# Four blocks of a decoder kernel joined into one, with each stage's first tile prepared in the stage before it

## The chip, the cores and the metric

The kernel runs on one core of a Trainium2 chip. The metric is the device time of one execution in microseconds (us); three runs of the kernel before are shown, and their median counts. The engines are named as in the profile: PE (matmul), PEld (its weight loads), DVE (VectorE), ACT (ScalarE), POOL (GpSimd) and SP (SyncE, which here only issues DMAs). "Queue" of an engine (SPq, POOLq) is its instruction stream, which runs in order.

## The reference, cut to what matters

`x` holds 4 x 1024 tokens of width 512, the context 4 x 64 keys. Four residual stages follow one another:

```
x = x + tanh(g_xattn[0]) * attention0(layernorm(x), ctx)              # 16 heads of 32, causal mask
x = x + tanh(g_ffn[0])   * mlp0(layernorm(x))                          # shared MLP + one of 2 routed experts
x = x + tanh(g_xattn[1]) * attention1(layernorm(x), ctx)              # 16 heads, biases
x = x + tanh(g_ffn[1])   * (layernorm(layernorm(x)) * ln_g + ln_b)      # 1/sqrt(variance + 1e-5) in both

mlp0:  top1 = argmax(softmax(x @ gate_w.T));  masked_e = x where top1 == e, else 0
       routing = sum_e(relu(masked_e @ w1[e] + b1[e]) @ w2[e] + b2[e])
       shared  = relu(x @ sw1 + sb1) @ sw2 + sb2                       # 512 -> 2048 -> 512
```

The fourth stage is written in the reference as a routed attention over a first axis of 4 with `cap = 4 // 16 = 0` chosen tokens, so nothing is added in it and its closing layernorm is what remains.

The kernel works out each token's MLP twice: with the shared weights, and with those of its own expert. What the other expert adds for a token is a constant row (`fallback`), as masked tokens enter as zeros. The fourth stage runs inside the second attention, on each finished tile.

## The kernel before, in words

All matrix products are made of three matmuls over two fp32r halves of each operand (`product3`, L78 to L80): a high half written by ACT and a low half, the difference, written by DVE or POOL. A tile is 512 tokens, in four groups of 128 rows; there are 8 tiles. Tokens of a tile are loaded, normalised (statistics on DVE, `rstd` by a power on POOL, `shift` on DVE, the scaling on ACT), and turned (16 PE transposes) before they are multiplied.

`program` (L1332) runs five parts, each with its own memory, semaphores and `nc.Block()`. A block ends when every engine has finished and has met the others; then its semaphores are cleared, all engines meet again, and the next block starts with nothing loaded.

- `context`: keys and values of both attentions.
- `attention(0)`: PE's order is written out by hand. An opening (turn tile 0, its queries, turn tile 1, four score groups) is followed by 8 steps of 24 uses of four PSUM banks (`FULL_STEP`). Step u does the values and output of tile u, the scores of tile u+1, and turns tile u+2. Step 6 has no tile to turn (`NO_XT_STEP`), step 7 only turns probabilities, multiplies by the values and makes the four outputs (`LAST_STEP`). The raw weights Wq and Wo are loaded into the two buffers of `res`, so the residual rows of tiles 0 and 1, and behind them on SP's queue the load of tile 2, wait for `w_ready` (L376, L377, L382).
- `mlp(False)`, here the shared part (tiles named `ms_`): all 16 weight chunks (128 hidden columns each, 512.5 KB) are loaded and split once, in the first tile, through a ring of 2 stage buffers, by ACT (L1090) and POOL (L1018, L1019), and stay. Per chunk j PE does `up(s, j+1)` (12 matmuls), then `down(s, j)` (12 matmuls); ACT applies the relu twice (L1117), DVE makes the low half (L1237). `gate_scores` on DVE scores the two experts (L1149). In the last tile `places` makes the permuted list of tokens, POOL scatters it to DRAM with 32 indirect DMAs (L1062), and `fall_rows` makes the fallback rows.
- `mlp(True)`, the routed part (`mr_`): 9 tiles (the last of 256 rows) of tokens gathered by POOL's indirect DMAs (L997) from the list; weights of the tile's expert are loaded anew for every tile through a ring of 4; rows are scattered back (L1005).
- `attention(1)`: as the first, with a closing layernorm on POOL, ACT and DVE, whose three rows (`ln_g`, `ln_b`, bias) are loaded at the start.

The parts of each `mlp` block that the steps below speak of:

```
turn(0)                                  # PE, before the loop over tiles (L1305)
def body(s, more):
    up(s, 0)
    for j in range(CH):
        if j + 1 < CH: up(s, j + 1)
        if j == CH - 2 and more: turn(s + 1, (0, 1))
        ...
        down(s, j)
```

## Time and profile before

| | |
|---|---|
| three runs | 2417.15, 2419.30, 2422.62 us; median 2419.3 us |
| the profiled execution: span | 2419.3 us |
| what lies around the span | the profiled execution's span is the median run's time: nothing is added |
| PE busy | 2198.9 us (91%), 10308 matmuls |
| DVE, ACT, POOL busy | 1084.3, 908.7, 880.9 us (45%, 38%, 36%) |
| mean granted TensorE clock | 0.959 |

How to read it: PE's matmuls are pipelined and their ends are modelled, so its busy time is no measure of its peak. PEclk 1.0 is TensorE at 2.4 GHz, 0.5 at 1.2 GHz. In a timeline row, the bracket is the engine's idle time before the row and what released it. "Issue to landing" of a DMA runs from its instruction to its last semaphore update.

By blocks, the span divides as follows (read from the start of each block's first instruction): context to 42.8 us, first attention to 418.5, shared part to 1186.5, routed part to 2016.3, second attention to 2419.3.

### The profile page before, as it was taken

What the parts mean: (1) busy time and instruction counts of PE and PEld (TensorE: products, weight loads), DVE (VectorE), ACT (ScalarE), POOL (GpSimd) and SP (SyncE); (2) the same over time, 40 slices, a digit from 0 to 9 for tenths busy, and PEclk for the clock granted to TensorE, in tenths of its full rate; (3) what the DMA queues carried; (4) which work ended last, traced back from release to release, by engine and by line L of the source; (5) the groups of instructions that cost most, each with busy time, mean ns of one, the idle gap of its engine ahead of it and who ended that gap; (6) DMA issues with size and microseconds to landing.
All of it is one profiled execution on the core that took longest, in us unless ns stands there. A gap on an engine that the chain in (4) does not pass through costs nothing. (4 is left out here: it accounts for less than half of the span.)

```text
span 2419.3 us, 28779 instructions
## 1 busy us (share of the span) xinstructions
PE 2198.9 (91%) x10308; PEld 1808.3 (75%) x10308; DVE 1084.3 (45%) x1695; ACT 908.7 (38%) x1344; POOL 880.9 (36%) x778
## 2 busy tenths in 40 slices
PE   4799997799999999999599999999999984798995
PEld 4688886588888888887478888788888873677884
DVE  4687875432332332332122232332332133888885
ACT  3344442432222222222244444444444443345452
POOL 1122221420000000005165665665565561367675
PEclk8899999799999999999799999999999997999998
DMA  7122131411201101101243443443443433111311
GB/s 251 54 79 75 57 113 54 163 46 60 70 6 63 69 5 65 69 3 59 79 144 101 140 142 102 145 143 97 150 143 96 140 122 118 57 57 66 104 40 70
DMA packets 113139, 218.74 MB, mean 90 GB/s; under 512 B 36888, under 2 KB 37417, under 8 KB 112812
## 3 DMA queue, kind: packets, MB, share of 16 engines
q1 hardware_dynamic: 103884, 191.04, 24.3%
q0 software_dynamic: 9184, 26.76, 3.2%
q8 instruction: 44, 0.72, 0.1%
q14 instruction: 27, 0.22, 0.0%
HBM read 177.89 MB, written 39.88 MB: 90 GB/s over the span
## 5 line engine op out<-in xcount | busy, mean ns | idle before, releaser
L1237 DVE TENSOR_TENSOR mr_h<-mr_hidden,mr_h 128x512 fp32r<-128x512 f32 (+1 forms) x144 | 150.7, 1047 | 532.5 <-ACT mr_h L1117 532.5
L1019 POOL TENSOR_TENSOR mr_w<-mr_stage,mr_w 128x1024 fp32r<-128x1024 f32 x144 | 316.5, 2198 | 0.0
L1237 DVE TENSOR_TENSOR ms_h<-ms_hidden,ms_h 128x512 fp32r<-128x512 f32 x128 | 88.7, 694 | 485.2 <-ACT ms_h L1117 485.2
L1117 ACT ACTIVATE ms_hidden<-ms_hid,ms_b 128x512 f32<-128x512 f32 x128 | 88.0, 688 | 503.2 <-PE ms_hid L80 503.2
L1117 ACT ACTIVATE mr_hidden<-mr_hid,mr_b 128x512 f32<-128x512 f32 (+1 forms) x144 | 95.6, 664 | 420.4 <-PE mr_hid L80 420.4
L425 POOL TENSOR_TENSOR a_prob<-a_prob,a_inv 128x1024 f32<-128x1024 f32 x64 | 125.9, 1969 | 290.2 <-DVE a_inv L611 290.2
L78 PE MATMUL mr_out<-mr_w,mr_h 128*128 128x512 f32 x544 | 218.3, 401 | 9.0 <-DVE mr_h L1237 9.0
L78 PE MATMUL mr_hid<-mr_xt,mr_w 128*128 128x512 f32 (+1 forms) x576 | 221.4, 384 | 1.5 <-DVE mr_xt L1159 1.5
L80 PE MATMUL mr_hid<-mr_xt,mr_w 128*128 128x512 f32 (+1 forms) x576 | 220.9, 384 | 0.0
L79 PE MATMUL mr_hid<-mr_xt,mr_w 128*128 128x512 f32 (+1 forms) x576 | 220.9, 383 | 0.0
L79 PE MATMUL mr_out<-mr_w,mr_h 128*128 128x512 f32 x544 | 215.6, 396 | 0.0
L80 PE MATMUL mr_out<-mr_w,mr_h 128*128 128x512 f32 x544 | 215.4, 396 | 0.0
L78 PE MATMUL ms_out<-ms_w,ms_h 128*128 128x512 f32 x512 | 204.7, 400 | 5.0 <-DVE ms_h L1237 5.0
L78 PE MATMUL ms_hid<-ms_xt,ms_w 128*128 128x512 f32 x512 | 202.7, 396 | 1.5 <-DVE ms_xt L1159 1.5
L79 PE MATMUL ms_out<-ms_w,ms_h 128*128 128x512 f32 x512 | 203.3, 397 | 0.0
L80 PE MATMUL ms_out<-ms_w,ms_h 128*128 128x512 f32 x512 | 203.2, 397 | 0.0
L80 PE MATMUL ms_hid<-ms_xt,ms_w 128*128 128x512 f32 x512 | 202.4, 395 | 0.0
L79 PE MATMUL ms_hid<-ms_xt,ms_w 128*128 128x512 f32 x512 | 202.3, 395 | 0.0
L1011 POOL TENSOR_TENSOR ms_rstd<-ms_mean_var,ms_eps 128x4 f32<-128x4 f32 x8 | 1.6, 199 | 523.8 <-DVE ms_mean_var L1135 523.8
L1090 ACT ACTIVATE mr_w<-mr_stage 128x1024 fp32r<-128x1024 f32 x144 | 152.8, 1062 | 27.6 <-DMA mr_stage<-w_all 27.6
L1018 POOL TENSOR_TENSOR mr_b<-mr_stage,mr_zero 128x1 f32<-128x1 f32 x144 | 42.8, 297 | 294.8 <-ACT mr_w L1090 293.7
L78 PEld LDWEIGHTS mr_out<-mr_w,mr_h 128*128 128x128 f32 x544 | 102.6, 189 | 36.3 <-DVE mr_h L1237 13.2
(213 smaller groups left out, 4935.7 us busy)
## 6 DMA issues: line engine op xcount, KB each, us to landing
mr_stage<-w_all SPq DMA_DIRECT2D x144, 512.5 KB, 3.6
a_x<-x SPq DMA_DIRECT2D x16, 1024.0 KB, 5.6
a_res<-x SPq DMA_DIRECT2D x16, 1024.0 KB, 6.6
ms_other<-w_all SPq DMA_DIRECT2D x32, 256.5 KB, 5.9
ms_stage<-w_all SPq DMA_DIRECT2D x16, 512.5 KB, 3.6
ms_x<-x SPq DMA_DIRECT2D x8, 1024.0 KB, 8.1
ms_res<-x SPq DMA_DIRECT2D x8, 1024.0 KB, 5.6
x1s<-ms_res SPq DMA_DIRECT2D x8, 1024.0 KB, 4.3
```

The lines of the kernel that those rows point to most:

```text
L78: pe.matmul(out, w[0], x[1], start=start, stop=False)
L79: pe.matmul(out, w[0], x[0], start=False, stop=False)
L80: return pe.matmul(out, w[1], x[0], start=False, stop=stop)
L425: pool.tensor_tensor(prob[:, par, i], prob[:, par, i], inv[:, i, :].unsqueeze(2).to_broadcast([P, HEADS, KEYS]), ALU.mult).then_inc(prob_r ...
L1011: pool.tensor_tensor(rstd[:, :], mean_var[:, :, 1], eps[:, :], ALU.add).then_inc(rstd_done, 1)
L1018: pool.tensor_tensor(b1[:, j:j + 1], stage[:, j % RING, 2 * D:WCOL], zero[:, 0:1], ALU.add)
L1019: pool.tensor_tensor(w_hl[:, 1, j], stage[:, j % RING, 0:2 * D], w_hl[:, 0, j].bitcast(F32), ALU.subtract).then_inc(w_ready, 1)
L1090: act.activation(w_hl[:, 0, j], stage[:, j % RING, 0:2 * D], ACT.Copy).then_inc(w_split, 1)
L1117: last = act.activation(dst, hid_bank[j % 2][:, 0:n], ACT.Relu, bias=b1[:, j:j + 1])
L1237: dve.tensor_tensor(h_hl[:, j % 2, 1, 0:n], hidden[:, j % 2, 0:n], h_hl[:, j % 2, 0, 0:n].bitcast(F32), ALU.subtract).then_inc(hid_ready, 1)
```

## The change

`context` keeps its own block. The four other parts become functions that hand back one stream per engine, and `program` calls them one after the other inside a single block, with one set of semaphores, one map of SBUF (`everything`, with fixed places such as `X_AT`) and one of PSUM (the score banks of the attention are the `hid` and `turn` banks of the MLP). The barriers and semaphore clears between the parts are gone; dependences between parts are waits on each other's semaphores. Constants (`ident`, `mask`, ...) and the gates are made and loaded once.

What is moved:

- **Attention, raw weights** go to a buffer of their own (`raw`, in the MLP's stage buffers) instead of `res`. The residual loads of tiles 0 and 1 wait for nothing; in the second attention the three rows (`rows`) share memory with `raw` and are loaded only when `w_ready` is 2, and DVE waits for them (`rows_in`).
- **First attention, step 6** becomes a full step: its `x` load is tile 0 of the MLP, out of the first attention's own output, normalised and turned there into `xt`. SP also issues the first two weight chunks and the gate rows in it.
- **Shared part**: no `turn(0)`; PE starts with `up(0, 0)`. ACT and POOL split chunks 0 and 1 behind their last work of the attention; SP issues chunk 2 behind the attention's last stores. Chunk slots of 8 KB alias the attention's memory. In the first tile one group's `gate_scores` follows each of chunks 0 to 3; for later tiles one group follows each of chunks 12 to 15 of the tile before (all four stood at chunk 13).
- **Last shared tile**: `places` follows chunk 1 (was 2), the list is scattered from chunk 0 on, SP reads expert and start back, gathers the first routed tile in it, and loads four routed chunks; statistics at chunk 11, `shift` at 12, scaling at 13, three splits at 13 to 15, the turn at 14 and 15.
- **Second attention**: raw weights are loaded when the last routed chunk is split, ACT makes `wq`'s high half when three pieces of the last tile are done, POOL clears `kbd` and `vbd` before the last two scatters; SP issues `x` when all scatters have landed.

```diff
-    attention(nc, 0, x, x1, wq[0], wo[0], bq[0], gates, k_dram[0], v_dram[0], None)
-    mlp(nc, False, x1, x1, x1s, w_all, gates, gate_w, mlp_rows, order, experts, starts, fallback)
-    mlp(nc, True, x1, x1s, x2, w_all, gates, None, None, order, experts, starts, fallback)
-    attention(nc, 1, x2, out, wq[1], wo[1], bq[1], gates, k_dram[1], v_dram[1], rows1)
+    with ExitStack() as ctx:
+        core = Core(nc, ctx, gates)
+        ctx.callback(core.clear)
+        a0 = attention(core, 0, x, x1, wq[0], wo[0], bq[0], k_dram[0], v_dram[0], None)
+        ml = mlp(core, x1, x1s, x2, w_all, gate_w, mlp_rows, order, experts, starts, fallback)
+        a1 = attention(core, 1, x2, out, wq[1], wo[1], bq[1], k_dram[1], v_dram[1], rows1)
+        block = ctx.enter_context(nc.Block())
...
+        @block.scalar
+        def _(act):
+            a0.scalar(act)
+            ml.scalar(act, a0)
+            act.wait_ge(ml.piece_done, ml.ALL_PIECES - CH + 3)
+            a1.scalar(act)
...
 # attention, SP
+    def sync(sp, mlp):
         if final:
+            sp.wait_ge(mlp.w_ready, mlp.ALL_CHUNKS)
+            sp.dma_start(raw[:, 0], wq.rearrange("(k p) n -> p k n", p=P)).then_inc(w_in[0], 16)
+            sp.dma_start(raw[:, 1], wo.rearrange("(k p) n -> p k n", p=P)).then_inc(w_in[1], 16)
+            sp.dma_start(bias_q[:, :], bq).then_inc(small_in, 16)
+            sp.wait_ge(mlp.scattered_out, mlp.ALL_SCATTERED)
             sp.dma_start(x[:, 0], xv[0]).then_inc(x_loaded[0], 16)
             sp.dma_start(x[:, 1], xv[1]).then_inc(x_loaded[1], 16)
             sp.wait_ge(cleared, 2)
             load_k(sp, 0)
             load_v(sp, 0)
...
-            for t in range(2):
-                sp.wait_ge(w_ready, t + 1)
-                sp.dma_start(res[:, t], xv[t]).then_inc(res_loaded[t], 16)
+        for t in range(2):
+            sp.dma_start(res[:, t], xv[t]).then_inc(res_loaded[t], 16)
+        if final:
+            sp.wait_ge(w_ready, 2)
+            for r in range(3):
+                sp.dma_start(rows[:, r, :], row_dram[r:r + 1, :].to_broadcast([P, D])).then_inc(rows_in, 16)
...
+                if s.beyond:
+                    sp.wait_ge(stored, 16 * (s.u - 1))
+                    sp.dma_start(x[:, s.par], ov[0]).then_inc(x_loaded[s.par], 16)
...
+            if s.beyond:
+                sp.wait_ge(w_ready, 2)
+                mlp.first_loads(sp)
...
-            step(Step(NT - 2, 0, NT // 2 - 1, use, hi, NO_XT_STEP, True, False, True))
+        step(Step(NT - 2, 0, NT // 2 - 1, use, hi, PENULT, True, not final, True, not final))
+    PENULT = NO_XT_STEP if final else FULL_STEP
...
 # mlp, SP, first shared tile and last shared tile
+                if is_at(s, 0):
+                    for j in range(2, CH):
+                        sp.wait_ge(w_ready, j - 1)
+                        sp.dma_start(stage[:, j % 2, 0:WCOL], w_all[0][j]).then_inc(shared_in[j % 2], 16)
+                        if j == 4:
+                            shared_loads(0)
+                        if j == 7:
+                            next_x(0)
...
+        def first_routed():
+            sp.wait_ge(chain, PLANNED)
+            sp.dma_start(experts, expert_i[:, :]).then_inc(facts_out, 16)
+            sp.dma_start(starts, start_i[:, :]).then_inc(facts_out, 16)
+            sp.wait_ge(facts_out, 32)
+            e = tile_expert(NT)
+            rows = list_rows(tile_start(NT), NT)
+            sp.wait_ge(scattered, 16 * GROUPS)
+            sp.dma_start(x_list[:, :], rows).then_inc(x_list_in, 16)
+            sp.wait_ge(fall_terms, 4 * NT)
+            for j in range(RING):
+                sp.dma_start(stage[:, j, 0:WCOL], w_all[e + 1][j]).then_inc(routed_in[j], 16)
...
 # mlp, POOL
+                if is_at(s, NT - 1) and j == 0:
+                    first_lists()
+                if is_at(s, NT - 1) and j == 1:
+                    pool.wait_ge(turn_full, KC * (NT - 1))
+                    pool.wait_ge(scored, SUB * NT)
+                    gather(x, x_list, x_list_in, x1, x_gathered, NT)
...
+        pool.wait_ge(piece_done, ALL_PIECES - CH + 9)
+        clear_pairs(pool)
+        for g in range(groups(LAST)):
+            scatter(LAST, g, 2 + 2 * SUB + g)
...
 # mlp, DVE
+                if more and j == (11 if is_at(s, NT - 1) else 8):
+                    norm_stats(s + 1, to_routed)
+                if more and j == (12 if is_at(s, NT - 1) else 10):
+                    norm_shift(s + 1)
...
+                if is_at(s, 0) and j < SUB:
+                    gate_scores(0, j)
+                if not to_routed and j >= CH - SUB:
+                    gate_scores(s + 1, j - (CH - SUB))
...
 # mlp, ACT, before its loop over tiles
-            split(0, 0)
-            norm(0)
...
+        for j in range(AHEAD):
+            split(0, j, False)
...
 # mlp, PE
-            turn(0)
...
+                if j == CH - 2 and more:
+                    if is_at(s, NT - 1):
+                        pe.wait_ge(fall_row, 2)
+                    turn(s + 1, (0, 1))
```

## Rows read from the trace of the kernel before

**Rows 1.** first line of the profile page

```profile
span 2419.3 us, 28779 instructions
```

**Rows 2.** busy time in four stretches: us, engines (instructions), granted clock, DMA

```profile
core 0: us, PE busy (x) PEld busy (x) DVE busy (x) ACT busy (x) POOL busy (x), PEclk, DMA share, GB/s
...
111.80:115.30 3.50, 3.50 (x9) 2.72 (x10) 3.33 (x11) 1.08 (x2) 0.23 (x2) 0.51 0.02 5
...
451.02:456.60 5.58, 5.58 (x13) 4.41 (x14) 0.54 (x1) 0.00 (x0) 0.00 (x0) 0.50 0.93 308
...
713.50:804.20 90.70, 90.70 (x401) 73.79 (x400) 27.64 (x56) 25.11 (x40) 1.21 (x2) 1.00 0.13 46
...
1212.10:1217.80 5.70, 5.70 (x14) 4.44 (x15) 0.00 (x0) 1.23 (x3) 4.24 (x4) 0.50 0.42 122
```

**Rows 3.** timeline of the matmul engine: start, us, instruction, idle before, releaser

```profile
109.80 0.66 PE L772 MATMUL a_bank<-a_ident,a_prob 128*128 128x128 f32 x4 [2.78 <-DVE a_qt L617]
...
165.10 1.06 PE L719 MATMUL a_bank<-a_ident,a_x 128*128 128x128 f32 x8 [1.48 <-ACT a_x L505]
...
431.94 1.94 PE L1276 MATMUL ms_turn<-ms_ident,ms_x 128*128 128x128 f32 x8 [17.29 <-ACT ms_x L1076]
...
451.02 0.79 PE L78 MATMUL ms_out<-ms_w,ms_h 128*128 128x512 f32 x1 [5.00 <-DVE ms_h L1237]
...
713.53 1.03 PE L1276 MATMUL ms_turn<-ms_ident,ms_x 128*128 128x128 f32 x8
...
1206.04 1.94 PE L1276 MATMUL mr_turn<-mr_ident,mr_x 128*128 128x128 f32 x8 [27.75 <-ACT mr_x L1076]
...
2031.95 3.65 PE L719 MATMUL a_bank<-a_ident,a_x 128*128 128x128 f32 x16 [30.54 <-ACT a_x L505]
...
2081.40 0.66 PE L772 MATMUL a_bank<-a_ident,a_prob 128*128 128x128 f32 x4 [1.91 <-DVE a_qt L617]
```

**Rows 4.** around the first shared tile: timeline, costliest groups, DMA issues

```profile
407.38 8.42 SPq L406 DMA_DIRECT2D x<-a_res  x4
...
438.49 2.88 DVE L1149 CUSTOM_DVE_ANT_0 ms_product<-ms_x,ms_gate_rows 128x512 f32<-128x512 f32 x1
...
L1019 POOL TENSOR_TENSOR mr_w<-mr_stage,mr_w 128x1024 fp32r<-128x1024 f32 x144 | 316.5, 2198 | 0.0
...
L1117 ACT ACTIVATE ms_hidden<-ms_hid,ms_b 128x512 f32<-128x512 f32 x128 | 88.0, 688 | 503.2 <-PE ms_hid L80 503.2
...
L1090 ACT ACTIVATE mr_w<-mr_stage 128x1024 fp32r<-128x1024 f32 x144 | 152.8, 1062 | 27.6 <-DMA mr_stage<-w_all 27.6
...
ms_stage<-w_all SPq DMA_DIRECT2D x16, 512.5 KB, 3.6
```

**Rows 5.** last shared tile and first routed gather: timeline of DVE and POOL

```profile
1091.33 0.69 DVE L1237 TENSOR_TENSOR ms_h<-ms_hidden,ms_h 128x512 fp32r<-128x512 f32 x1 [2.05 <-ACT ms_h L1117]
...
1100.06 1.21 POOL L1062 DMA_INDIRECT order<-ms_token,ms_place  x1 [60.49 <-DVE ms_first_f L1205]
...
1140.77 0.96 POOL L1062 DMA_INDIRECT order<-ms_token,ms_place  x1 [0.30 <-issue]
...
1151.79 0.69 DVE L1237 TENSOR_TENSOR ms_h<-ms_hidden,ms_h 128x512 fp32r<-128x512 f32 x1 [5.64 <-ACT ms_h L1117]
...
1198.39 2.47 DVE L1130 BATCH_NORM_STATS2 mr_stats<-mr_x 128x6 f32<-128x512 f32 x4 [17.26 <-DMA mr_x<-x,mr_x_list]
```

**Rows 6.** end of the routed block by its line; start of the second attention

```profile
L819 POOLq DRAIN  x2: 8397/15785/23173, 1125.8 to 2007.1; - x2
...
2016.29 0.40 SPq L363 DMA_DIRECT2D a_x<-x  x1
...
2026.48 2.29 DVE L565 TENSOR_TENSOR a_wq<-a_res,a_wq 128x2048 fp32r<-128x2048 f32 x1 [1.69 <-ACT a_wq L499]
```

**Rows 7.** openings of the two attentions: timeline of DVE and of SP's queue

```profile
108.40 0.69 DVE L577 BATCH_NORM_STATS2 a_stats<-a_x 128x6 f32<-128x512 f32 x1 [8.00 <-DMA a_x<-x]
...
2072.13 0.51 SPq L382 DMA_DIRECT2D a_x<-x  x1
```

1908 lines of the change are left out of this document (984 added, 924 removed).

## The prediction

> **What bounds the kernel now.** I read the page's first line [rows 1], then cut the span at the block ends, then listed PE's idle time with what ended it, and last read the other engines around each long idle. Nothing lies around the span: 2419.3 us is both the profiled execution and the median of the runs, so the sum is made against it.
>
> Inside the MLP tiles PE is the bound and has nothing to give: a steady shared tile is 90.70 us busy in 90.70 us at clock 1.00, 401 matmuls, so 0.226 us each [rows 2]. Its long idles stand at the block ends: 17.29, 27.75 and 30.54 us [rows 3], each released by ACT's normalisation of the next stage's first tile. Around them there is more that isn't idle and is still lost. PE's last matmul before the first of them ended at 431.94 - 17.29 = 414.65, before the second at 1206.04 - 27.75 = 1178.29, before the third at 2031.95 - 30.54 = 2001.41 [rows 3]. After each, PE turned a tile with nothing beside it, and ran at 1.2 GHz (clock 0.50) for a while: 13 matmuls in 5.58 us, 14 in 5.70 us [rows 2], 0.407 us each against 0.226.
>
> **The change, part by part.**
>
> *Attention, steady steps; MLP, steady tiles; the key and value part.* Same instructions in the same order, except that `gate_scores` stands one group at a time. PE has no idle time there now, so I cost this at nothing. Constants made first delay the `kbd` loads by about 1.3 us, under the load of `x`, the split of `wq` and the first queries: nothing.
>
> *Opening of the first attention.* The load of tile 2 now waits behind `w_ready` 2 on SP's queue, because the residual buffers hold raw weights. DVE sat 8.00 us on it, with the low half of query 1 queued behind [rows 7], and PE waited 2.78 us for that half [rows 3]. After the change the load goes out some 35 us sooner and has landed long before. The clock was at 0.51 in 111.80 to 115.30, right behind this idle [rows 2]: 3.50 us that lose 3.50 x (1 - 0.226/0.407) = 1.6 us. Gain 2.8 + 1.6 = 4.4 us; bounds 2.8 and 5.5 (another half microsecond of idle stands behind it).
>
> *First attention to shared part.* Before, from 414.65 to 456.60, PE got 24 up matmuls and 13 more done: 41.95 us. At full clock they take 37 x 0.226 = 8.4 us. What else stays:
>
> - The turn moves into step 6. Sixteen transposes are two groups of 1.03 us [rows 3], 2.1 us; a steady step also idles 1.48 us before its turn for ACT's scaling [rows 3]. So 2.1 to 3.6 us; step 6 without it was about 2.5 us shorter than its neighbours, which I take.
> - A new wait. Chunks 0 and 1 are split while PE makes the four outputs, but chunk 2 is behind the last store on SP's queue, which was issued by 407.38 + 8.42 = 415.80 [rows 4]. It lands 3.6 us later (419.4), ACT splits it and chunk 3, which landed meanwhile, in 2 x 1.06, then runs two relus of 0.69 [rows 4]; DVE adds 0.69 [rows 5]: 423.7. PE starts `up(0, 0)` at 414.65, ends `up(0, 1)` 24 x 0.226 = 5.4 us later at 420.1, and waits 3.6 us in `down(0, 0)`. If SP or ACT were not in order, this would be nothing.
> - The clock. The 5.00 us idle before 451.02 [rows 3] was followed by clock 0.50, which cost 5.58 - 13 x 0.226 = 2.6 us [rows 2]. I take that for the 3.6 us wait too; bounds 0 and 2.6.
> - Later in the tile, chunk 5 is issued behind 2 MB of `res` and `other`, and chunk 8 behind the next `x`, which waits for the gate scores. I find PE's need for the relus behind them 0 to 5 us away and take 0.5 us.
>
> Gain 41.95 - 8.4 - 2.5 - 3.6 - 2.6 - 0.5 = 24.3 us; bounds 18 and 28.
>
> The Trainium skill (SBUF — State Buffer, section Who interferes with whom) says that a DVE instruction with two SBUF inputs and a GpSimd instruction that reads SBUF exclude one another for the whole instruction. The trace agrees: one gate product took 2.88 us beside a POOL split of 2.2 to 2.4 us [rows 4], four times what it takes alone. By that rule the new places of the splits and the gate scores could cost; in the sum they cost what the 0.5 us above holds, and the rival on the first shared tile prices the rest.
>
> *Shared to routed part.* Before, from 1178.29 to 1217.80, 39.5 us, PE did a turn and 14 matmuls. After, the 14 take 3.2 us at full clock and the turn 2.1 us inside tile 7. Is anything new on the path? DVE must have the first routed tile's statistics before the low half of chunk 11. `places` comes one chunk sooner: from the low half of chunk 1 at 1091.33 it takes 0.7 + 2.2 us to the place list, so the scatter starts near 1094.5 instead of 1100.06 [rows 5]. The 32 indirect DMAs took 1100.06 to 1141.7 [rows 5], so they end at 1136.2 and land by 1138.3. The list load adds about 2 us; expert and start are read meanwhile. The gather took 8.8 us from POOL's start at 1189.6 to the statistics at 1198.39 [rows 5], so `x` lands at about 1149.2. DVE's chunk 11 came at 1151.79 [rows 5]; statistics and means (3.0 us) end at 1152.2 and the low half at 1152.9. PE needs it after `up(12)` at about 1156: 3 us to spare. Stores, scatter back and residual gather keep their cover. Gain 39.5 - 3.2 - 2.1 = 34.2 us; bounds 24 and 36.
>
> *Routed part to second attention.* This wait can't go away: `x2` must be scattered first. The last scatter had landed when POOL's drain began at 2007.1; the drain took 8.4 us (the shortest of two at that line) and SP issued `x` only at 2016.29 [rows 6]. Now SP waits for the scatters alone: 9.2 us. DVE then idled 1.69 us for `wq`, with `shift` queued behind its low half (2.29 us) [rows 6]; `wq` now comes early and that goes: 1.6 us. The rest of the chain, with the low half still in it, stays, and so does the low clock behind the idle. Against it: `rows` are now issued after `w_ready` 2, where the load of `x` went out at 2072.13 [rows 7]. Three issues take 2.0 us and the last lands some 2.5 us later; DVE stands in front of it with query 0's low half queued behind. But PE was held until 2081.40 by the same DVE waiting for tile 2 [rows 3], whose load now shares no queue with a residual load. So 0 to 4 us, taken as 2, between the ends. Gain 9.2 + 1.6 - 2 = 8.8 us; bounds 5 and 12.
>
> *End.* The closing chain is as before.
>
> Sum: 4.4 + 24.3 + 34.2 + 8.8 = 71.7 us, so 2347.6 us. I say 2348.
>
> **The rivals.**
>
> *The first routed gather is late.* SP's chain in tile 7 (facts out, reads, list) or POOL's 32 scatters run longer than in the trace. [...] For it: seven steps in a row, none of them seen under load; against it: all but two have a row. 2352 to 2362.
>
> *The first shared tile starves.* Chunk 5 or chunk 8 comes after ACT's turn, and every relu is queued behind a split on ACT. The ring of 2 takes 3.6 + 1.06 + 2.35 us a slot, less than two chunks of PE (11 us), so it recovers after each disturbance, but each can cost 2 to 5 us with the clock behind. 4 to 12 us more: 2352 to 2360. This is also where the port rule of the Trainium skill named above would show.
>
> *More is gained.* The 3.6 us wait doesn't lower the clock, the row loads stay under the load of `x`, the opening gives its other half microsecond: 2336 to 2341.
>
> *The other side: the clock.* PE then works from the first attention to the end of the routed part without a rest of over 4 us. If the granted clock fell in that stretch, each microsecond at 0.50 would lose 0.445 us; the gain is gone from 71.7/0.445 = 161 us on, and 250 us of it give about 2459. Against it: in the steady tile the clock is 1.00 throughout [rows 2], and nothing in the long stretches now shows otherwise.
>
> *The overlap isn't had at all* (say the first routed tile had to wait for the shared output): only the barrier and drain time would go, about 5 + 4.4 + 7 + 9 us, 2394. The diff gathers from `x1`, written long before, so this is hardly open.
>
> **How the numbers follow.** Forecast (2341 to 2352) 0.60; late gather 0.12; starved first tile 0.13; more gained 0.10; little overlap 0.02; clock, or another cost on every tile, 0.02; the rest lies between. The range to be right 8 times in 10 takes the forecast and most of both neighbours: 2337 to 2362. About 0.2% (5 us) is what a measurement of this kernel can tell from no change. Faster 0.97, same 0.01, slower 0.02.
>
> **What the changed kernel's profile would show.** Idle of 17.3 and 27.8 us gone; one of about 3.6 us before the first `down`, released by DVE's low half, and half clock behind it; 19 to 20 us instead of 30.54 before the second attention. In tile 7, DVE's statistics released by the gather at about 71 us after the tile's start, and no PE idle in front of chunk 11's `down`. No 2.78 us idle in the first opening. In the second, DVE waiting about 2.5 us for `rows`. Wrong would be: PE idle inside tile 7 (late gather), idles at chunks 2 to 6 of the first shared tile (starved), a steady tile over 91 us (a cost on every tile), or clock below 1 between them.

## The result, and the profile after

The changed kernel takes 2365.94 us (median of 4 runs, 2364.59 to 2367.54) against 2419.8 us of the kernel before on the same chip (4 runs): ratio 0.9774, 95% interval 0.9759 to 0.9789. It is faster by 54 us. The forecast was 71.7 us faster, 2348, with a range of 2337 to 2362: the direction was right, and the time lies 4 us above the range.

The profiled execution has a span of 2365.6 us, against 2419.3 before [rows 1]. Its run took 2367.54 us, so here 1.9 us lie around the span, where the prediction had nothing. Stretches are compared by the spans. Below stand the first line of its page and, from its costliest groups, the line of POOL's splits. A split is POOL's subtraction that makes the low half of a weight chunk. 2,408 ns is the mean over all 160; in the routed part's 144 it is 2,400, against 2,198 before [rows 4]:

```profile
span 2365.6 us, 28809 instructions
...
L1062 POOL TENSOR_TENSOR ml_w<-ml_stage,ml_w 128x1024 fp32r<-128x1024 f32 x160 | 385.2, 2408 | 0.0
```

**Where the time went.** The cleanest marks are DVE's first residual instruction of a tile, since PE's last matmul of the tile releases it in both kernels. In the timeline of DVE of the kernel before, for tile 0, tile 6, the first and the last whole routed tile, and the half tile:

```profile
539.10 1.41 DVE L1259 SCALAR_TENSOR_TENSOR ms_res<-ms_out,ms_gate,ms_res 128x512 f32<-128x512 f32 x2 [1.39 <-PE ms_out L80]
...
1084.59 0.75 DVE L1259 SCALAR_TENSOR_TENSOR ms_res<-ms_out,ms_gate,ms_res 128x512 f32<-128x512 f32 x1 [1.38 <-PE ms_out L80]
...
1306.72 0.75 DVE L1259 SCALAR_TENSOR_TENSOR mr_res<-mr_out,mr_gate,mr_res 128x512 f32<-128x512 f32 x1 [1.39 <-PE mr_out L80]
...
1945.99 0.75 DVE L1259 SCALAR_TENSOR_TENSOR mr_res<-mr_out,mr_gate,mr_res 128x512 f32<-128x512 f32 x1 [1.92 <-PE mr_out L80]
...
2001.52 0.75 DVE L1259 SCALAR_TENSOR_TENSOR mr_res<-mr_out,mr_gate,mr_res 128x512 f32<-128x512 f32 x1 [1.83 <-PE mr_out L80]
```

and the same five marks in the changed kernel:

```profile
514.03 0.75 DVE L1309 SCALAR_TENSOR_TENSOR ml_res<-bank,gate,ml_res 128x512 f32<-128x512 f32 x1 [1.50 <-PE bank L120]
...
1053.74 0.75 DVE L1309 SCALAR_TENSOR_TENSOR ml_res<-bank,gate,ml_res 128x512 f32<-128x512 f32 x1 [1.49 <-PE bank L120]
...
1253.45 0.75 DVE L1309 SCALAR_TENSOR_TENSOR ml_res<-bank,gate,ml_res 128x512 f32<-128x512 f32 x1 [1.32 <-PE bank L120]
...
1893.89 0.75 DVE L1309 SCALAR_TENSOR_TENSOR ml_res<-bank,gate,ml_res 128x512 f32<-128x512 f32 x1 [1.90 <-PE bank L120]
...
1955.11 0.75 DVE L1309 SCALAR_TENSOR_TENSOR ml_res<-bank,gate,ml_res 128x512 f32<-128x512 f32 x1 [1.83 <-PE bank L120]
```

Differences of neighbouring marks give the account; the last column is what the prediction's terms say of the same stretch.

| stretch | before | after | change | forecast |
|---|---|---|---|---|
| start to tile 0's residual | 539.10 | 514.03 | -25.1 | -28.7 |
| tile 0 to tile 6 | 545.49 | 539.71 | -5.8 | 0 |
| tile 6 to the first routed tile | 222.13 | 199.71 | -22.4 | -34.2 |
| seven whole routed tiles | 639.27 | 640.44 | +1.2 | 0 |
| the half tile | 55.53 | 61.22 | +5.7 | 0 |
| to the end of the span | 417.79 | 410.49 | -7.3 | -8.8 |

So 12 us of the 18 that are missing lie in the passage to the routed part, and 3.6 in the stretch up to tile 0. The tiles said to cost nothing came out between -5.8 and +5.7, each a balance of things that the prediction did not hold.

**PE's idle times.** The timeline of PE, with the idle time before a row and its releaser in brackets. The idles of 17.29 and 27.75 us [rows 3] are gone; these stand in the same stretches now:

```profile
421.09 0.79 PE L118 MATMUL bank<-ml_w,ml_h 128*128 128x512 f32 x1 [4.01 <-DVE ml_h L1283]
...
436.01 0.50 PE L118 MATMUL bank<-ml_w,ml_h 128*128 128x512 f32 x1 [1.52 <-DVE ml_h L1283]
...
454.73 0.50 PE L118 MATMUL bank<-ml_w,ml_h 128*128 128x512 f32 x1 [2.11 <-DVE ml_h L1283]
...
869.72 0.55 PE L1321 MATMUL pair<-ident,x_tiles 128*128 128x128 f32 x3 [0.71 <-DVE xt L1214]
...
1130.77 0.79 PE L118 MATMUL bank<-ml_w,ml_h 128*128 128x512 f32 x1 [7.09 <-DVE ml_h L1283]
...
1171.20 0.50 PE L118 MATMUL bank<-ml_w,ml_h 128*128 128x512 f32 x1 [3.98 <-DVE ml_h L1283]
...
1298.72 0.50 PE L118 MATMUL bank<-ml_w,ml_h 128*128 128x512 f32 x1 [1.85 <-DVE ml_h L1283]
...
1933.18 0.79 PE L118 MATMUL bank<-ml_w,ml_h 128*128 128x512 f32 x1 [6.78 <-DVE ml_h L1283]
...
1975.64 0.69 PE L765 MATMUL bank<-ident,x_tiles 128*128 128x128 f32 x2 [20.64 <-ACT x_tiles L549]
...
2023.52 0.80 PE L118 MATMUL bank<-xt,a_wq 128*128 128x512 f32 x1 [4.19 <-DVE a_qt L661]
```

The row at 869.72 stands for one in every steady shared tile, the row at 1298.72 for seven, one in each of the first seven whole routed tiles (1.83 to 1.92 us); the eighth has none. The first and the second to last are forecast idles (3.6, and 19 to 20 us). The others are not.

**The clock.** Busy time by stretch, as in [rows 2]: the first stretch stands behind the 4.01 us idle, the second is a steady shared tile, the third holds the end of the 7.09 us idle.

```profile
core 0: us, PE busy (x) PEld busy (x) DVE busy (x) ACT busy (x) POOL busy (x), PEclk, DMA share, GB/s
421.09:424.50 3.41, 3.41 (x8) 2.74 (x9) 3.38 (x4) 0.02 (x1) 2.17 (x1) 0.51 0.82 223
718.90:808.90 90.00, 89.28 (x402) 73.67 (x401) 27.40 (x56) 25.27 (x40) 1.21 (x2) 1.00 0.13 47
1127.70:1134.50 6.80, 3.73 (x9) 2.96 (x10) 5.55 (x12) 2.37 (x4) 4.10 (x4) 0.50 0.00 0
```

PE is at 1.2 GHz (clock 0.51) in the first: 8 matmuls in 3.41 us lose 8 x (0.427 - 0.227) = 1.6 us. In the third it got only 9 matmuls done at the low clock and lost 1.8 us. The steady tile shows clock 1.00, and so does all of the stretch from 458.7 to 1127.7 us, in which PE has no idle over 0.73 us until the one of 7.09 begins. Between there and the half tile the clock was low six times, for 3.4 or 6.8 us each, always beside one of the idles listed: at the two long ones and at four of the seven in the routed tiles.

**Tile 7.** The chain to the first routed gather, in the timelines of POOL, SP's queue and DVE: last indirect DMA of the order, list load, gather, statistics, and the low half of chunk 11 behind them.

```profile
1104.62 1.34 POOL L1069 DMA_INDIRECT order<-ml_token,ml_place  x1 [0.30 <-issue]
...
1112.24 0.38 SPq L989 DMA_DIRECT2D ml_x_list<-order  x1
...
1116.66 0.20 POOL L1039 TENSOR_TENSOR ml_carrier<-zero 128x1 f32<-128x1 f32 x1 [10.70 <-DMA ml_x_list<-order]
1117.39 0.99 POOL L1041 DMA_INDIRECT x_tiles<-x,ml_x_list  x1 [0.54 <-issue]
...
1127.19 2.47 DVE L1180 BATCH_NORM_STATS2 ml_stats<-x_tiles 128x6 f32<-128x512 f32 x4 [13.19 <-DMA x_tiles<-x,ml_x_list]
...
1130.06 0.66 DVE L1283 TENSOR_TENSOR ml_h<-ml_hidden,ml_h 128x512 fp32r<-128x512 f32 x1
```

Against the forecast, from the low half of chunk 1 (1091.33 before, 1060.42 after, so 30.91 us earlier): POOL's scatters were to end at 1105.3 and ended at 1105.96, nearly right. They were to land 2.1 us later; SP, which waits for them, issued the list load 6.3 us later. The list was to take 2 us and took 4.4. The gather, from POOL's start to the statistics, was to take 8.8 us and took 10.5. Together 8.3 us, with 0.7 for the later end of the scatters, and x came at 1127.19 where 1118.3 was forecast. Of the 9.0 us, 3 were to spare, less 1.4 because PE was earlier, so 7.3 had to be lost; the idle is 7.09. SP stood 38.1 us on those scatters, by its waits, so it is their landing that was late and not its own reads.

**The first routed tile.** SP's queue issued tile 7's store and then the first tile's chunk 4; ACT waited for that chunk with its relus behind it.

```profile
1159.20 0.38 SPq L1013 DMA_DIRECT2D x1s<-ml_res  x1
...
1163.45 1.94 SPq L1022 DMA_DIRECT2D ml_stage<-w_all  x4
...
1166.97 1.06 ACT L1144 ACTIVATE ml_w<-ml_stage 128x1024 fp32r<-128x1024 f32 x1 [6.61 <-DMA ml_stage<-w_all]
```

In a steady routed tile SP runs four chunks ahead. At the seam it can't: the store waits for the end of tile 7, and three register loads stand behind it (1159.63 to 1162.97).

### The profile page after: what moved, and what is told of

It reads as the page before. It is cut to its first block, busy times and chain, and to the rows that moved or that the text cites. A ratio compares the mean times of both kernels' runs of the same rounds, so it can differ in the third digit from the quotient of the medians.

```text
span 2365.6 us, 28809 instructions
## 1 busy us (share of the span) xinstructions
PE 2167.8 (92%) x10308; PEld 1805.3 (76%) x10308; DVE 1098.2 (46%) x1695; ACT 907.2 (38%) x1341; POOL 916.8 (39%) x761
## 4 chain that ended last, share of the span: by engine, by line
PE 70%; DVE 10%; POOL 6%; issue 5%; ACT 3%; DMA 3%; SPq 0%; POOLq 0%; DVEq 0%; ACTq 0%
PE bank L118 13%; PE bank L119 13%; PE bank L120 13%; PE pair L120 9%; PE pair L118 9%; PE pair L119 9%; DVE ml_h L1283 3%; POOL a_prob L470 1%; POOL order L1069 1%; POOL a_normed L505 1%; PE bank L818 1%; DMA ml_stage<-w_all 1%; ACT x_tiles L549 1%; DVE a_top L644 1%; PE pair L1321 1%
## 5 line engine op out<-in xcount | busy, mean ns | idle before, releaser
L1283 DVE TENSOR_TENSOR ml_h<-ml_hidden,ml_h 128x512 fp32r<-128x512 f32 (+1 forms) x272 | 258.4, 951 | 997.2 <-ACT ml_h L1165 994.4
L1165 ACT ACTIVATE ml_hidden<-pair,ml_b 128x512 f32<-128x512 f32 (+1 forms) x272 | 184.0, 677 | 894.9 <-PE pair L120 890.7
L118 PE MATMUL bank<-ml_w,ml_h 128*128 128x512 f32 x1056 | 422.2, 400 | 43.7 <-DVE ml_h L1283 43.7
L118 PE MATMUL pair<-xt,ml_w 128*128 128x512 f32 (+1 forms) x1088 | 417.3, 384 | 0.0
L120 PE MATMUL pair<-xt,ml_w 128*128 128x512 f32 (+1 forms) x1088 | 417.2, 383 | 0.0
L119 PE MATMUL pair<-xt,ml_w 128*128 128x512 f32 (+1 forms) x1088 | 417.1, 383 | 0.0
L119 PE MATMUL bank<-ml_w,ml_h 128*128 128x512 f32 x1056 | 416.9, 395 | 0.0
L120 PE MATMUL bank<-ml_w,ml_h 128*128 128x512 f32 x1056 | 416.7, 395 | 0.0
L1062 POOL TENSOR_TENSOR ml_w<-ml_stage,ml_w 128x1024 fp32r<-128x1024 f32 x160 | 385.2, 2408 | 0.0
L118 PEld LDWEIGHTS bank<-ml_w,ml_h 128*128 128x128 f32 x1056 | 201.5, 191 | 91.8 <-DVE ml_h L1283 50.7
L118 PEld LDWEIGHTS pair<-xt,ml_w 128*128 128x128 f32 x1088 | 205.3, 189 | 40.7
L119 PEld LDWEIGHTS pair<-xt,ml_w 128*128 128x128 f32 x1088 | 205.2, 189 | 40.8
L120 PEld LDWEIGHTS pair<-xt,ml_w 128*128 128x128 f32 x1088 | 205.1, 188 | 40.1
L120 PEld LDWEIGHTS bank<-ml_w,ml_h 128*128 128x128 f32 x1056 | 201.6, 191 | 43.1
L119 PEld LDWEIGHTS bank<-ml_w,ml_h 128*128 128x128 f32 x1056 | 201.9, 191 | 40.3
L1144 ACT ACTIVATE ml_w<-ml_stage 128x1024 fp32r<-128x1024 f32 x160 | 169.4, 1059 | 50.6 <-DMA ml_stage<-w_all 50.6
L1165 ACT ACTIVATE ml_h<-pair,ml_b 128x512 fp32r<-128x512 f32 (+1 forms) x272 | 182.1, 669 | 0.0
L118 PE MATMUL bank<-a_wo,a_heads_t 128*128 128x512 f32 x256 | 100.9, 394 | 11.5 <-DVE a_heads_t L667 11.5
```

What stands on the lines that cost most here:

```text
L118: pe.matmul(out, w[0], x[1], start=start, stop=False)
L119: pe.matmul(out, w[0], x[0], start=False, stop=False)
L120: return pe.matmul(out, w[1], x[0], start=False, stop=stop)
L1062: pool.tensor_tensor(w_hl[j][:, 1], stage[:, ring, 0:2 * D], w_hl[j][:, 0].bitcast(F32), ALU.subtract).then_inc(w_ready, 1)
L1144: act.activation(w_hl[j][:, 0], stage[:, ring, 0:2 * D], ACT.Copy).then_inc(w_split, 1)
L1165: last = act.activation(dst, hid_bank[j % 2][:, 0:n], ACT.Relu, bias=b1[:, j:j + 1])
```

## What makes a routed tile wait: the splits

In the kernel before, in a steady routed tile, the timelines of POOL and DVE show one low half that stood 4.54 us behind two splits in a row. PE waited 0.34 us for it.

```profile
1346.83 2.01 POOL L1019 TENSOR_TENSOR mr_w<-mr_stage,mr_w 128x1024 fp32r<-128x1024 f32 x1
...
1348.93 1.99 POOL L1019 TENSOR_TENSOR mr_w<-mr_stage,mr_w 128x1024 fp32r<-128x1024 f32 x1
...
1346.93 4.54 DVE L1237 TENSOR_TENSOR mr_h<-mr_hidden,mr_h 128x512 fp32r<-128x512 f32 x1 [4.86 <-ACT mr_h L1117]
```

In the changed kernel, at the same place of the tile:

```profile
1293.22 2.43 POOL L1062 TENSOR_TENSOR ml_w<-ml_stage,ml_w 128x1024 fp32r<-128x1024 f32 x1
...
1295.76 2.35 POOL L1062 TENSOR_TENSOR ml_w<-ml_stage,ml_w 128x1024 fp32r<-128x1024 f32 x1
...
1292.77 5.90 DVE L1283 TENSOR_TENSOR ml_h<-ml_hidden,ml_h 128x512 fp32r<-128x512 f32 x1 [4.63 <-ACT ml_h L1165]
```

DVE was ready first, at 1292.77, while POOL made the last of four indirect DMAs (1292.11 to 1293.06); POOL's first split then went in, and at 1295.7 POOL's second went in ahead of DVE once more. The Trainium skill (SBUF — State Buffer, section Who interferes with whom) has the shared pair of ports held for a whole instruction, with the other engine blocked. The trace agrees: the low half takes 0.69 us alone and 5.90 here. In the half tile one stood 8.63 us behind four splits, three of them begun after it was ready.

Who is next at the end of a split is not fixed. In the changed kernel there are 16 ends of a split at which a low half had waited over 0.2 us and POOL's next split followed at once: DVE was next at 5 of them and was passed over at 11. What decides it no run shows. The indirect DMAs are not what holds DVE: of 30 low halves that ran beside such DMAs and beside no other work of POOL, 29 took 0.69 us and one 0.74.

The two kernels differ in how long a split takes. In the routed tiles before, the splits of slots 2 and 3 took 2.00 us and those of slots 0 and 1 2.40; after, all take 2.33 to 2.44. The slots stood at 0, 4, 8 and 12 bytes modulo 16 before (4,100 bytes each) and stand all at 0 now (4,128).

**Raw weights moved by 8 bytes.** The changed kernel with

```diff
-sp.dma_start(stage[:, j % RING, 0:WCOL], ...)
+sp.dma_start(stage[:, j % RING, 2:2 + WCOL], ...)
-pool.tensor_tensor(w_hl[j][:, 1], stage[:, ring, 0:2 * D], ...)
+pool.tensor_tensor(w_hl[j][:, 1], stage[:, ring, 2:2 + 2 * D], ...)
```

and the same in the other loads and in ACT's split.

> The changed kernel, with the raw weights 8 bytes further on in each of the four stage slots (slots at 8 modulo 16 instead of 0 modulo 16; before, slots 2 and 3 stood at 8 and 12 modulo 16 and their splits took 2.00 us instead of 2.40). Theory: the place within 16 bytes sets the split's duration, and the slow splits are what makes each routed tile wait: DVE's low half stood 5.90 us behind two splits in a row (4.54 before), PE idled 1.87 us in each of seven tiles and 6.78 us in the last half tile. Then all splits take 2.00 us here, the low half about 5.1 us, PE's idle falls to about 1.0 us a tile and to about 4 in the last one: 7 x 0.8 + 3 = 9 us, with the four half-clock stretches of 3.4 us (1.5 each) perhaps gone too: 2351 to 2358. Rival: the duration comes from the distance of the two weight halves; then splits stay 2.40 and the time 2366. Second rival: splits get shorter but DVE is shut out by the gather's descriptors in front of them just the same: about 2362.

Measured: 2333.78 us, ratio to before 0.9639 (0.9621 to 0.9657). The line of its splits from the costliest groups, and the same place of the tile in its timelines of POOL and DVE:

```profile
L1062 POOL TENSOR_TENSOR ml_w<-ml_stage,ml_w 128x1024 fp32r<-128x1024 f32 x160 | 320.8, 2005 | 0.0
```

```profile
1283.18 2.00 POOL L1062 TENSOR_TENSOR ml_w<-ml_stage,ml_w 128x1024 fp32r<-128x1024 f32 x1
1285.13 0.64 POOL L1061 TENSOR_TENSOR ml_b<-ml_stage,zero 128x1 f32<-128x1 f32 x1
1285.74 1.99 POOL L1062 TENSOR_TENSOR ml_w<-ml_stage,ml_w 128x1024 fp32r<-128x1024 f32 x1
...
1283.94 1.79 DVE L1283 TENSOR_TENSOR ml_h<-ml_hidden,ml_h 128x512 fp32r<-128x512 f32 x1 [4.75 <-ACT ml_h L1165]
```

Every split of the routed part takes 1.99 to 2.02 us, and the gain is 32 us where I expected 8 to 15. The direction was right and the size not: I had expected a shorter wait behind two splits, and DVE waits behind one. POOL's indirect DMAs end at 1283.02, before the low half is ready, and at the end of the first split DVE is next although POOL's second is queued: its bias copy (1285.13) takes 0.64 us instead of 0.2, and the split begins behind DVE. In this run DVE was next at all 12 such ends. Why it is next here and not in the changed kernel is open. The seven whole routed tiles of the table fall from 640.4 to 621.0 us (88.8 us each, the last 88.1), with no idle and no half clock, and the half tile from 61.2 to 51.7: 19.4 + 9.5 = 29 of the 32 us.

**The pile cut, splits left slow.** To see whether the pile is the cause and not the split as such:

```diff
 # POOL, at chunk 6 of a routed tile; part 0 is row groups 0 and 1, part 1 is 2 and 3
-                    gather(res, res_list, res_list_in, x1s, res_gathered, s)
+                    gather(res, res_list, res_list_in, x1s, res_gathered, s, 0)
+                if routed and j == 7 and groups(s) > 2:
+                    gather(res, res_list, res_list_in, x1s, res_gathered, s, 1)
...
```

> The changed kernel (splits still 2.40 us), with POOL's gather of the residual in a routed tile cut in two: two rows groups at chunk 6, two at chunk 7, with the split between. Theory: what shuts DVE out is a row of POOL work without a gap, four indirect DMAs and two splits that have piled up behind them; DVE's low half then took 5.90 us and PE idled 1.87 us in each of seven tiles. With the pile cut, no low half takes over 3 us, the 1.87 us go in all seven tiles and the half clock behind four of them: 7 x 1.9 + 4 x 1.5 = 19 us less, about 2347; the last half tile keeps its own pile (8.63 us), for its two gathers stay together. Rival: only the 2.40 us a split takes counts, and with a chunk's work of POOL spread thinner DVE meets a split in two chunks instead of one: each is 2 to 3 us, PE waits for none, but nothing else is gained either, or the second half of the gather is late for the residual sum at chunk 10: 2355 to 2366.

Measured: 2344.64 us, 0.9683 (0.9664 to 0.9703). Splits at 2,405 ns in the mean, the low halves at that place 0.80 and 0.89 us, the whole routed tiles from the second on 88.8 us and the last 88.1, as with the moved slots, the half tile 61.57 (61.2 in the changed kernel). The first theory holds, 2.4 us better than its sum (2347). So what the whole tiles lose is the pile, and not the 0.4 us that each split takes longer. The rest of what the moved slots gained lies in the half tile, which this edit leaves alone: 9.9 of the 10.9 us between the two.

## What makes the tiles faster: the matmuls' pace

The shared tiles became 1.0 us shorter (545.49 to 539.71 us for six) although PE had no idle in them before. ACT's first relu of a chunk shows the pace: one chunk is 24 matmuls. Timeline of ACT, before and after:

```profile
737.70 0.69 ACT L1117 ACTIVATE ms_hidden<-ms_hid,ms_b 128x512 f32<-128x512 f32 x1 [4.30 <-PE ms_hid L80]
...
743.26 0.69 ACT L1117 ACTIVATE ms_hidden<-ms_hid,ms_b 128x512 f32<-128x512 f32 x1 [4.30 <-PE ms_hid L80]
```

```profile
737.38 0.69 ACT L1165 ACTIVATE ml_hidden<-pair,ml_b 128x512 f32<-128x512 f32 x1 [4.17 <-PE pair L120]
...
742.83 0.69 ACT L1165 ACTIVATE ml_hidden<-pair,ml_b 128x512 f32<-128x512 f32 x1 [4.17 <-PE pair L120]
```

5.56 us against 5.44 (5.45 and 5.43 in turn): 232 ns and 227 ns a matmul at full clock. With 16 chunks a tile this is worth 16 x 0.12 = 1.9 us a tile. The diff says nothing of it; what it changed around the matmuls is where their operands lie. Five runs looked for what matters. "Modulo 1024" below is a place in bytes in its partition, less the largest multiple of 1024 in it.

*Distance of high and low weights* (before, `w_hl` as [P, CH, 2, 2 * D] instead of [P, 2, CH, 2 * D]).

> The kernel before, with one edit: the high and the low half of a chunk's weights stand side by side, 4 KB apart, as in the changed kernel, and no longer 64 KB apart. Theory: the distance of the two halves sets the pace of the matmuls. In a steady shared tile their starts were 231 to 236 ns apart before and are 226 to 227 after. Then this kernel shows 227, its shared tile falls from 90.9 to about 89.1 us, and the time by 16.5 tiles x 1.8 = 30 us to about 2390. Rival: the pace hangs on something else of the memory map (the place of the turned tile or of the hidden layer, the PSUM banks); then the starts stay 231 to 236 apart and the time stays 2419. Second question: POOL's splits took 2.00 us in stage slots 2 and 3 and 2.40 in slots 0 and 1 before, and 2.40 in all slots after. If the distance of the halves sets this, all take 2.40 here; if the stage slot does, the pattern stays.

Measured: 2420.57 us, 1.0002 (0.9991 to 1.0012). Pace and splits unchanged (232; slots 0 and 1 2.40, slots 2 and 3 2.00). The distance of the two halves sets neither the pace nor the split's duration.

*Place modulo 64* (before, with 32 bytes ahead of the split weights).

> The kernel before, with 32 bytes of padding between the raw weights and the split weights of both MLP stages; nothing else. The raw slots add up to 8,200 and 16,400 bytes, so all that stands behind them (split weights, x, its turned halves, the hidden layer) began at 32 modulo 64 and now begins at 0 modulo 64, as in the changed kernel, where the matmuls of the MLP tiles start 226 to 227 ns apart instead of 229 to 236. Theory: the place modulo 64 sets the pace. Then the starts are 227 apart here, a shared tile falls from 90.87 to about 89.1 us and the time by about 30 us to 2390. Rival: the PSUM banks or something else of the new block sets it; then the time stays 2419. The splits' slots move not at all, so they keep 2.40 and 2.00.

Measured: 2421.24 us, 1.0000 (0.9988 to 1.0013): a chunk took 5.56 and 5.60 us in turn. The theory falls.

*Places modulo 1024* (before, with two paddings).

```diff
 stage = sb("stage", [P, RING, WCOL])
+sb("pad", [P, 248])
 w_hl = sb("w", [P, 2, CH, 2 * D], F32R)
 b1 = sb("b1", [P, CH])
+sb("pad2", [P, 240])
 x = sb("x", [P, SUB, D])
```

> The kernel before, with 992 bytes of padding behind the raw weights and 960 behind the biases in both MLP stages, so that split weights, x, its turned halves, the hidden layer and its halves stand at the same places modulo 1024 as in the changed kernel (128). Theory: the matmuls' pace in the MLP tiles, 229 to 236 ns before and 226 to 227 after, hangs on places at a coarser step than the 64 bytes already tried; then it is 227 here and the time falls by about 30 us to 2390. Rival: it hangs on none of this (but on the one block, or on how far apart the tiles lie); then it stays, and the time at 2420.

Measured: 2390.62 us, 0.9873 (0.9858 to 0.9888); a shared tile takes 88.86 us. 30 us are gained with two lines of padding and no instruction changed. Six shared tiles fall from 545.5 to 533.2 us, seven routed ones only from 639.3 to 629.5, since PE idles 1.1 us in six of them where it had idled 0.35.

*All of the changed kernel's map moved by 32 bytes.*

> The changed kernel with its whole memory map 32 bytes further on. The opposite test for the matmuls' pace: before, the MLP stages' tiles began at 32 modulo 64. Theory of the place: the pace in the MLP tiles falls back from 227 to 229 to 236 ns, a shared tile rises from 89.96 to about 91.5 us, and the time by 16.5 x 1.8 = 30 us to 2396. Rival: the pace doesn't hang on the place; 2366. The split's duration must stay 2.40 us by either, since slots and split weights move together.

Measured: 2366.42 us, 0.9777 (0.9762 to 0.9792): nothing moved, so with all operands 32 bytes further on the pace stays.

*The second padding alone* (before, 960 bytes behind the biases).

> The kernel before, with 960 bytes of padding behind the biases alone, in both MLP stages. Split weights stay at 160 modulo 1024 (as in the run of the changed kernel moved by 32 bytes, which kept its pace), and x, its turned halves and the hidden layer's halves, which stood 64 bytes off them modulo 1024, now stand at 160 too. Theory: what sets the matmuls' pace is where the two operands lie relative to each other; the 64 bytes of biases between them cost 5 ns a matmul. Then the pace is 227 and the time 2390 to 2391, as with both paddings. Rival: the place of the split weights counts as well; then the pace stays at 229 to 236 and the time at 2420, or between.

Measured: 2390.6 us, 0.9876 (0.9856 to 0.9896). Its ACT timeline:

```profile
736.30 0.69 ACT L1118 ACTIVATE ms_hidden<-ms_hid,ms_b 128x512 f32<-128x512 f32 x1 [4.17 <-PE ms_hid L80]
...
741.75 0.69 ACT L1118 ACTIVATE ms_hidden<-ms_hid,ms_b 128x512 f32<-128x512 f32 x1 [4.17 <-PE ms_hid L80]
```

The pace is 227, with the split weights where they had stood. So their own place doesn't set it, and the 64 bytes of `b1` between them and the activations, with what they do to the activations' place, cost 30 us in each run of the kernel before. That the place of the two relative to each other counts fits all seven kernels: 64 bytes apart modulo 1024 is slow, 0 is fast. But it is argued, not shown, because the activations' own place fits as well. By the places given with the padded kernels and the moved one they stood at 128 or 160 modulo 1024 in the fast kernels, and at 224 or, 32 bytes further on, 256 in the slow ones. A run that moves weights and activations together to 224 would tell. Both products are hit: in the tile of the timeline above, matmuls of `up` start 229.8 ns apart in the mean and those of `down` 233.2, against 226.7 and 227.4 with both paddings. Only offsets of 64 bytes and of 0 were tried, so the step (1024, or less) is open too.

## The waits at the seams

**Later statistics in tile 7** (changed kernel: statistics at chunk 13 instead of 11, shift at 14 instead of 12, ACT's normalisation at 14 instead of 13).

> The changed kernel, with the statistics of the first routed tile at chunk 13 of tile 7 instead of 11, their shift at 14 instead of 12, and ACT's normalisation at chunk 14 instead of 13. Theory: the gather was 8.7 us later than forecast (list scatters landed at 1112.2, x at 1127.2), and PE idled 7.09 us because the low half of chunk 11 was queued behind DVE's wait for it; half clock followed for 6.8 us. With the wait two chunks later (10.9 us) it is covered: 7.1 + 3.0 = 10 us less, 2356. Rival: the normalisation is now what comes late, and PE waits in front of the turn instead; then some 3 us of idle return there, 2359 to 2363.

Measured: 2360.81 us, 0.9749 (0.9734 to 0.9764), 5 us less than the changed kernel, half of what I expected. PE is idle nowhere in tile 7, and the stretch from tile 6's to tile 7's residual falls from 102.71 to 93.59 us: the 9.1 us are there. The first routed tile gives back 1.2 us, the half tile 0.8 and the start 0.5, so the profiled span is 6.7 us shorter; the medians differ by 5.1, and the five runs range over 5 us. The rival's 3 us did not come.

**Loads ahead of tile 7's store** (changed kernel).

```diff
 e = first_routed()
+for j in range(RING, RING + AHEAD):
+    sp.wait_ge(w_ready, chunk(NT, j - RING, True))
+    sp.dma_start(stage[:, j % RING, 0:WCOL], w_all[e + 1][j]).then_inc(routed_in[j % RING], 16)
 sp.wait_ge(out_ready, SUB * (s + 1))
 sp.dma_start(ov[s], res[:]).then_inc(stored, 16)
```

> The changed kernel, with SP issuing chunks 4 to 6 of the first routed tile as soon as their stage slots are free, ahead of tile 7's store. Theory: chunk 4 was issued at 1163.45, behind the store at 1159.20 (which waits for the end of the tile) and behind three register loads, and landed at 1166.97; ACT stood in front of it with its relus queued behind, and PE idled 3.98 us in front of the second down of the first routed tile, with 3.4 us of half clock (1.5) behind it. Here the idle goes: 5.5 us less, 2360.5. Rival: chunk 7 is now the one that is late, by as much; then 2366.

Measured: 2360.18 us, 0.9744 (0.9725 to 0.9762). The idle at the start of the first routed tile is gone and none stands at chunk 7; that tile's stretch falls from 97.01 to 92.64 us. The theory holds.

**Loads of the first shared tile** (changed kernel: `shared_loads(0)` behind chunk 6 instead of 4, `next_x(0)` behind 9 instead of 7).

> The changed kernel, with the loads of the residual and of the other experts' pieces in the first shared tile behind chunk 6 instead of 4, and that of the next x behind chunk 9 instead of 7. Theory: chunk 5 was in SP's queue behind 2 MB and landed 8 us after its issue, chunk 8 was issued only when the gate scores were done and landed at 450.5; ACT stood in front of each with its relus queued behind, and PE idled 1.52 and 2.11 us, with 3.4 us of half clock behind the second. Both go: 3.6 + 1.5 = 5 us less, 2361. Rival: the same wait moves to chunk 7 (behind the 2 MB), and 2 us of the gain come back: 2363.

Measured: 2360.99 us, 0.9747 (0.9726 to 0.9767). The idles of 1.52 and 2.11 us and the half clock behind the second are gone; only the one in front of the first down (4.4 us here) is left.

**The gate scores** (changed kernel).

```diff
-if not to_routed and j >= CH - SUB:
-    gate_scores(s + 1, j - (CH - SUB))
+if not to_routed and CH - SUB <= j < CH - 1:
+    for i in {CH - 4: (0, 1), CH - 3: (2,), CH - 2: (3,)}[j]:
+        gate_scores(s + 1, i)
```

> The changed kernel, with the gate scores of the next tile at chunks 12 (two groups), 13 and 14, and none behind chunk 15. Theory: spread one group a chunk, the last group's two products (1.5 us) stand on DVE in front of the low halves of the turn, and PE, which has no idle in a shared tile before the change, waits 0.72 us between the two halves of each turn, about 1 us a tile with the slower rest of the turn. Seven tiles: 7 us less, 2359; a steady shared tile falls from 89.96 to about 88.9 us. Rival: the 0.7 us is ACT's (its high halves), and nothing moves: 2366.

Measured: 2359.39 us, 0.9746 (0.9728 to 0.9763); a steady shared tile takes 88.82 us. In the changed kernel DVE's timeline shows what stood in front of the turn's low halves:

```profile
868.07 0.69 DVE L1203 CUSTOM_DVE_ANT_0 ml_product<-x_tiles,ml_gate_rows 128x512 f32<-128x512 f32 x1
...
868.98 1.28 DVE L1214 TENSOR_TENSOR xt<-pair,xt 128x512 fp32r<-128x512 f32 x2
```

ACT's high half was ready at 867.2, the low half began at 868.98. "`gate_scores` stands one group at a time" was costed at nothing and costs 1.1 us in each of seven tiles.

**The three rows** (changed kernel: in a place that held the gate rows, loaded before x).

> The changed kernel, with the three rows of the last layer norm in a place of their own and loaded before x of the second attention. Theory: DVE waited for them from 2015.6 to 2021.5 and PE 4.19 us for the low half of query 0 behind that wait, at half clock; with the rows there, DVE goes on at once: 3 to 4 us less, and some of the half clock behind it, 2361 to 2363. Rival: tile 2 of x, issued behind the rows at 2016.9, is what DVE waits for next, and only 1 us is gained: 2365.

Measured: 2359.98 us, 0.9750 (0.9731 to 0.9769). In the changed kernel DVE stood 5.98 us in front of them:

```profile
2021.53 1.28 DVE L725 TENSOR_SCALAR a_rows<-a_rows,gate 128x512 f32<-128x512 f32 x3 [5.98 <-DMA a_rows<-rows]
```

Here it doesn't wait, and the idle of 4.19 us is gone. The gain of 6 us is above the 3 to 4 expected: the half clock now ends 10.2 us after it fell instead of 17.1.

**The edits together.** Five of them, and then with the gate scores and with chunks 2 and 3 of the first shared tile loaded into the two empty slots:

```diff
-for j in range(2):
-    sp.dma_start(stage[:, j, 2:2 + WCOL], w_all[0][j]).then_inc(shared_in[j], 16)
+for j in range(4):
+    sp.dma_start(stage[:, j, 2:2 + WCOL], w_all[0][j]).then_inc((shared_in + early_in)[j], 16)
...
```

> The changed kernel with five of the edits tried together: raw weights 8 bytes further on in their slots, statistics of the first routed tile two chunks later, chunks 4 to 6 of that tile loaded ahead of tile 7's store, the first shared tile's residual, pieces and x loaded two chunks later, the three rows in a place of their own. Theory: the causes are separate, so what is left of each idle in the run with the moved slots goes as well: from 2333.8, 4.5 + 1.5 us in tile 7, 3.3 + 1.5 in the first routed tile, 0.6 in the first shared tile, 6 at the rows: 2316. Rival: with the splits at 2.00 us the others overlap it, and no more than half of this is left: 2325.

Measured: 2312.68 us, 0.9552 (0.9539 to 0.9565). Expected was 2316 if the causes are separate and 2325 if they overlap, so they are separate.

> The kernel with the five edits together (2312.7), the gate scores moved as above, and chunks 2 and 3 of the first shared tile loaded with chunks 0 and 1, into the two stage slots that stand empty then. Theory: chunk 2 was issued behind the last store of the attention (412.83 in the changed kernel, landed 416.72), and PE waited 4.01 us for the low half behind its split (5.5 us in the run with five edits), with half clock behind it. With the chunk there, the wait goes: 5.5 + 6.8 x 0.445 = 8 us, and the gate scores give 7: 2298. Rival: DVE's low half then meets POOL's splits of chunks 2 and 3 just the same, and 2 to 3 us of the wait stay: 2302.

Measured: 2299.5 us, 0.9500 (0.9481 to 0.9520), 119 us less than the kernel before and 66 less than the changed one. PE goes from 400.16 us to the half tile without an idle of 0.6 us, at clock 1.00 from 390.0 to 1861.1. The first down waits for nothing: the 4.0 us idle was the late chunk 2, as forecast. First line of its page:

```profile
span 2297.6 us, 28808 instructions
```

The ratios of the five single edits of this section lie at 0.9744 to 0.9750, and their intervals still overlap that of the changed kernel by 0.0003 to 0.0010. So no one of them is proved by its time alone; what bears each out is the stretch in its trace, and the time of all together.

## Why the prediction was outside its range, by its own steps

Each of the four gains came, and only the largest came out well outside its bounds (22.4 us for 24 to 36). Three steps failed. The list and gather chain of tile 7 was sized too short (the largest part of the 18 us), the queue of the first shared tile was given 0.5 us and cost 5, and the tiles "with nothing to give" did change, by amounts that cancel.

*Opening of the first attention, 4.4 us.* Right in kind. From the end of the query in front (94.45 us before, 96.01 after) to step 0's turn it was 30.59 us and is 25.01: 5.6, just above the upper bound. The 2.78 us idle is gone, the low clock with it. But all of this stretch starts 1.2 to 1.6 us later in the profiled execution, since the context and the first tile begin later; three other runs of the new block start as early as before (101.1 to 101.7 us for the first turn of probabilities, against 101.5), so I take this for no cost of the change.

*First attention to shared part, 24.3 us.* The new wait was sized well: 4.01 us for 3.6, released by DVE behind the split of chunk 2. The clock took 1.6 us of the 2.6. The moved turn cost 2.2 for 2.5 (from step 0's turn to PE's end in the attention it was 289.6 us before and is 291.8 in the run with five edits, where the low clock in that stretch lasts 6.8 us as before; in the changed kernel it lasts 3.4 and the stretch 290.6). The step that failed is **"Later in the tile, ... PE's need for the relus behind them 0 to 5 us away and take 0.5 us"**: two idles of 1.52 and 2.11 us and a second half-clock stretch (1.5 us) cost 5 us, which is what later loads gave back. That is the rival "the first shared tile starves", with its mechanism: chunk 5 behind 2 MB, chunk 8 behind x.

*Shared to routed part, 34.2 us.* This is the largest miss, 11.8 us. The step **"land by 1138.3. The list load adds about 2 us"** was mis-sized: 6.3 us to the landing where it has 2.1, and 4.4 for the list; no row of the prediction has either. The gather itself was 1.7 us longer. The rival "the first routed gather is late" has this mechanism. And a step was missing: chunk 4 of the first routed tile is behind tile 7's store and three register loads, 3.98 us and the clock.

*"Same instructions in the same order ... I cost this at nothing"* failed for the MLP tiles, and so did "PE is the bound and has nothing to give". The 0.226 us a matmul behind it is 90.70/401, a mean over 384 products and 16 transposes (8 in 1.03 us [rows 3]): the products stood at 0.232. The step hid three effects that nearly cancel. In six shared tiles the pace gave 12.3 us (545.5 to 533.2 with padding alone) and the gate scores took 6.8 back: -5.8 in the table, within 0.3. In seven routed tiles the pace gave 9.7 (639.3 to 629.5), and the changed kernel stands 10.9 above that: +1.2. In the half tile it stands 5.6 to 7.1 above the two padded kernels (55.7 and 54.1 us): +5.7. I put both down to slots 2 and 3, which now lie at slow places too; no run put only these two back. So of the 32 us that the moved slots gave, only some 17 are a cost of the change, for in the kernel before half of the routed splits were slow already.

That a forecast of nothing came out near the truth on the two longest stretches is luck.

*Routed part to second attention, 8.8 us.* Measured 7.3. The idle is 20.64 us for 19 to 20. The rows cost 6 us, as the run without their wait shows, and not 2: "Three issues take 2.0 us and the last lands some 2.5 us later" measured 1.3 and 4.6 us, behind 2 MB of residual.

*The clock, and little overlap.* Neither rival came. Between the attentions the clock was low only beside idles; with these gone it was 1.00 from 390.0 to 1861.1 us, in the last run.

## What to carry to other kernels

A change of the memory map is a change of every instruction that reads from it. List the start of each hot operand modulo 16, and of each matmul's operands modulo 1024, before and after, and look at the duration of one instruction by its slot, not at the mean of the group: 2,198 ns was 2.00 and 2.40 by halves.

At a seam between stages, walk each in-order queue across it. What runs four chunks ahead in the steady state stands behind the last store of the stage before.

Splits of POOL without a gap can shut out a DVE instruction with two SBUF inputs until the last of them. Spread indirect DMAs so that no two splits pile up, and don't put DVE work of 1.5 us between a turn and its low halves.
